# Power attention on one core: ScalarE squares the score tiles of two heads in one instruction

## The chip, the core and the metric

The program runs on one core of a Trainium2 chip. Five engines work in it, each with its own stream of instructions, and they meet only through semaphores: TensorE (PE, its weight loads are PEld), VectorE (DVE), ScalarE (ACT), GpSimd (POOL) and SyncE (SP, here the DMA issues). The metric is the device time of one execution in microseconds; lower is better. Matmul results land in PSUM, which the program calls `bank` (eight banks of 512 float32 columns); everything else lies in SBUF.

## The reference

A layer of three parts on x of 2 x 1024 x 128: half an FFN step with routed experts, attention, half an FFN step again. The change touches the attention alone, whose core is

```
s = q @ k^T                                   # 2 batches, 16 heads, head size 8, T = 1024
s = s - s.mean(-1);  mad = abs(s).mean(-1) + 1e-6;  s = s / mad * score_gain
s = where(causal, s, -1000)
r = maximum(s, 0) ** 4
att = r / (r.sum(-1) + 1e-6);  y = att @ v
```

Scaling by a positive number passes through maximum and the fourth power, so the kernel takes relu and fourth power of the unscaled scores and divides at the end. It needs three sums: of relu(s) over the whole row (for mad), of relu(s)^4 over the causal part (for the denominator), and of relu(s)^4 times v.

## The kernel before

`attention` (from L973) works on 32 heads as 8 **quads** of 4 heads (g = 0 to 3). A quad takes 5 **rounds** (r = 0 to 4). A round handles, for each of the four heads, one or two blocks of 128 rows of the causal triangle, packed so that one tile is 128 x 1024 (128 x 512 in round 4). A step (r, g) is one head in one round; "lower" is the causal part of the block, "upper" the rest of the row. This text writes relu(1,3) for the relu of round 1, head 3, and so on. In each step:

- PE (`fill`, L1074 to L1094) writes the lower scores, then the upper ones, into PSUM banks. `TILE_BANKS` fixes which bank a half tile uses; `wait_bank` waits for whoever last read that bank: DVE's relu, DVE's upper sum, or ACT's upper sum. Read out of that table: lower(2,2) reuses a bank of upper(2,0), lower(3,0) those of upper(2,2), and lower(3,2) those of upper(3,0); ACT reads all three of these uppers. lower(2,3) also reuses the bank of the first half of lower(2,2), which DVE reads.
- DVE takes relu and mask of the lower tile, in two halves of 512 columns, into a tile `Y` (L1182), and sums relu of the upper part for heads 1 and 3 (L1188), except for (2,3).
- ACT sums relu of the upper part for heads 0 and 2 and for (2,3) (L1211, followed by a read of the accumulator), and then squares `Y` into `Z` (L1221). After (1,3) and (3,3) it also takes the square of the square (L1225).
- POOL squares the other `Z` tiles once more (L1249), in the order of the steps.
- PE adds the finished tiles of earlier rounds into one accumulator bank (`add_piece`, L1125), spread over the steps by `plan`. ACT copies that bank out once a quad, between (1,1) and (1,2) (`evacuate`, L1200), and PE may begin the next sums only after that copy.

The order on every engine is the order in which `body` is written: per step, ACT does upper, then square, then perhaps fourth. Semaphores count instructions: `relu_done` (DVE's halves), `square_done` (ACT's squares), `upper_a` and `upper_v` (uppers read), `fourth_p` and `fourth_a`. A square waits for the relu of its own head; POOL's fourth waits for the square of its own head; a relu that reuses a `Y` tile waits for the square that read it, two rounds back.

The `Y` tiles of a round lie side by side in one tile of 4 x 1024 columns (4 x 512 in round 4), and so do the `Z` tiles.

Of the kernel before, what the change touches and what calls it, by code (L numbers as in the profile page):

```python
# [22 lines left out]
ACT = mybir.ActivationFunctionType  # L23

P = 128
B, T, C = 2, 1024, 128
# [13 lines left out]
G = 4  # L40
# [6 lines left out]
NR = len(ROUNDS)  # L47
STEPS = NR * G
# [8 lines left out]
def width(block):  # L57

    return T - block * P


def tile_blocks(r):

    main, extra = ROUNDS[r]
    out = [(main, main * P, main * P)]
    if extra is not None:
        out.append((extra, 0, extra * P))
    return out


def tile_low(r):

    main, extra = ROUNDS[r]
    return 0 if extra is not None else main * P
# [899 lines left out]
def attention(nc, m, sem, q_dram, k_dram, att_dram, store_rest, following):  # L974
# [6 lines left out]
    relus, powers = [wide_tile() for _ in range(2)], [wide_tile() for _ in range(NR - 1)] + [half_tile()]  # L981
    relus = [relus[0], relus[1], relus[0], relus[1], half_tile()]
    Y = lambda r, g: relus[r][:, g, :]
    Z = lambda r, g: powers[r][:, g, :]
    off = lambda r: SPAN if r == NR - 1 else 0
    sums = a.take(SPAN)
    acc = m.bank[:, ACC_BANK * SPAN:(ACC_BANK + 1) * SPAN]

    lower_ready, upper_ready = sem("lower_ready"), sem("upper_ready")
    relu_done, square_done = sem("relu_done"), sem("square_done")  # L990
# [21 lines left out]
    def upper_at(r, g, col):  # L1012

        half = halves(r)[0]
        return bank_of["upper", r, g, half] * SPAN + col - half * SPAN

    def quads(engine, body):


        body(0, 0, 1)  # L1020
        with engine.Fori(0, NQUAD // 2 - 1) as pair:
            body(2 * pair + 1, 1, pair + 1)
            body(2 * pair + 2, 0, pair + 2)
        body(NQUAD - 1, 1, NQUAD // 2)
# [4 lines left out]
    with nc.Block() as block:  # L1029
        @block.sync  # L1030
        def _(sp):
            def store(n):

                sp.wait_ge(sums_out, n)
                for g in range(G):
                    head = att_dram[bass.ds((n - 1) * G + g, 1)].rearrange("h k t -> (h k) t")
                    sp.dma_start(head, sums[32 * g:32 * (g + 1), :]).then_inc(sums_stored, 16)
                sp.wait_ge(sums_stored, 16 * G * n)
                sp.sem_inc(sums_free, 1)

            def body(q, buf, nth):
                if not last_quad(q):
                    if not first_quad(q):
                        sp.wait_ge(upper_ready, q * STEPS)
                    load_quad(nc, m, sp, q_dram, k_dram, q + 1, 1 - buf)
                if not first_quad(q):
                    store(q)

            sp.sem_inc(sums_free, 1)
            sp.wait_ge(m.qk_loaded[0], 16 * LOAD_DMAS)  # L1050
            store_rest(sp)
            sp.wait_ge(m.parts_stored, 16 * 4 * PARTS)
            quads(sp, body)
            merge.load(sp, att_dram)
            sp.wait_ge(sums_out, NQUAD)
            merge.load_last_quad(sp, sums, range(G // 2))
# [109 lines left out]
        @block.vector  # L1166
        def _(dve):
            def body(q, buf, nth):
                for r, g in steps:
                    before = {0: -3, 1: -2, 2: 0, 3: 1, 4: -1}[r]  # L1170
                    if r in (2, 3) or not first_quad(q):
                        dve.wait_ge(relu_summed, q * NR + before + 1)
                        dve.wait_ge(square_done, (q * NR + before) * G + g + 1)
                    if first_quad(q) and (r, g) == (NR - 1, 0):

                        dve.wait_ge(m.parts_stored, 16 * 4 * PARTS)
                    for half in halves(r):
                        dve.wait_ge(lower_ready, q * NRELU + relus_upto(r, g, half))
                        at = bank_of["lower", r, g, half] * SPAN
                        y0 = half * SPAN - off(r)  # L1180
                        mask = masks[:, 0, 0:SPAN] if r == NR - 1 else masks[:, r, half * SPAN:(half + 1) * SPAN]
                        nc.vector.scalar_tensor_tensor(Y(r, g)[:, y0:y0 + SPAN], m.bank[:, at:at + SPAN], 0.0, mask,  # L1182
                                                       ALU.max, ALU.mult).then_inc(relu_done, 1)
                    if by_v(r, g):
                        dve.wait_ge(upper_ready, q * STEPS + r * G + g + 1)
                        for blk, col, seq in tile_blocks(r):
                            src = m.bank[:, upper_at(r, g, col):upper_at(r, g, col) + width(blk)]
                            last = nc.vector.tensor_scalar(src, src, 0.0, 0.0, ALU.max, ALU.add,  # L1188
                                                           accum_out=m.upper[:, blk, bass.ds(q * G + g + N_HEAD, 1)])
                        last.then_inc(upper_v, 1)  # L1190
            quads(dve, body)
            merge.vector(dve)

        @block.scalar
        def _(act):
            def evacuate(n):

                act.wait_ge(power_summed, n * NR)
                act.wait_ge(sums_free, n)
                nc.scalar.activation(sums, acc, ACT.Copy).then_inc(sums_out, 1)  # L1200

            def body(q, buf, nth):
                for r, g in steps:
                    if (r, g) == (1, 2) and not first_quad(q):
                        evacuate(q)
                    n = q * STEPS + r * G + g + 1
                    if by_a(r, g):
                        act.wait_ge(upper_ready, n)
                        for blk, col, seq in tile_blocks(r):
                            src = m.bank[:, upper_at(r, g, col):upper_at(r, g, col) + width(blk)]  # L1210
                            last = nc.scalar.activation(src, src, ACT.Relu,  # L1211
                                                        accum_out=m.upper[:, blk, bass.ds(q * G + g + N_HEAD, 1)])
                        last.then_inc(upper_a, 1)
                    z = Z(r, g)[:, tile_low(r) - off(r):T - off(r)]
                    if not first_quad(q):
                        act.wait_ge(power_summed, (q - 1) * NR + r + 1)
                    elif (r, g) == (NR - 2, 0):

                        act.wait_ge(m.parts_stored, 16 * 4 * PARTS)
                    act.wait_ge(relu_done, q * NRELU + relus_upto(r, g, 1))  # L1220
                    nc.scalar.activation(z, Y(r, g)[:, tile_low(r) - off(r):T - off(r)], ACT.Square)\  # L1221
                        .then_inc(square_done, 1)
                    if sq_a(r, g):
                        act.wait_ge(square_done, n)
                        nc.scalar.activation(z, z, ACT.Square).then_inc(fourth_a, 1)  # L1225
            quads(act, body)
            evacuate(NQUAD)
            act.wait_ge(sums_out, NQUAD)
            merge.load_last_quad(act, sums, range(G // 2, G))
            merge.scalar(act)  # L1230

        @block.gpsimd
        def _(pool):
            def copy_v(q):

                src = m.V[:, bass.ds(q, 1), :, :].rearrange("p q n (g d) -> p (q n) g d", g=G)
                nc.gpsimd.tensor_copy(Vq[:, :, :, HALF_ROWS:HALF_ROWS + D], src).then_inc(vq_ready, 1)

            def body(q, buf, nth):
                for r, g in steps:  # L1240
                    if (r, g) == (1, 0) and not first_quad(q):
                        pool.wait_ge(power_summed, q * NR)
                        copy_v(q)
                    if sq_p(r, g):
                        pool.wait_ge(square_done, q * STEPS + r * G + g + 1)
                        lo = tile_low(r) - off(r)
                        hi = T - off(r)
                        z = Z(r, g)[:, lo:hi]
                        nc.gpsimd.tensor_tensor(z, z, z, ALU.mult).then_inc(fourth_p, 1)  # L1249
            copy_v(0)  # L1250
            quads(pool, body)
# [178 lines left out]
```

## Time and profile before

| | |
|---|---|
| median of 3 runs | 478.63 us (477.25 to 478.65) |
| the profiled execution's own time | 477.65 us |
| its span, first to last instruction | 475.9 us |
| busy over the span: PE / DVE / ACT / POOL | 86% / 83% / 68% / 59% |
| attention, from the first score matmul to ACT's last copy-out | 119.6 to 383.5 us |
| granted TensorE clock over the span, and inside the quads | 0.974, 1.00 |

The shares of busy time over the whole span say little here, since the three parts of the layer have different limits. Within the attention all four compute engines are busy 9 tenths or more of each slice. So the stage has to be read one quad at a time: how long a quad takes, who idles in it, and whom that engine waits for. A quad is measured here from one copy-out (L1200) to the next; the one from 291.34 us is used as the example. In a timeline row the first number is the start, the second the time from there to the end of the group; with a count above one, the instructions of a group follow each other, and each may start before the one ahead of it has fully ended.

### The profile page before, as it was taken

Reading aid. Unit: us, or ns where it says so; the run is one execution under the profiler, and the core shown is the slowest. Engines: PE = TensorE matmul, PEld = TensorE weight load, DVE = VectorE, ACT = ScalarE, POOL = GpSimd, SP = SyncE. Lnnn points to the kernel's source line nnn. Section 1 sums busy time; section 2 is a strip of 40 time slices with the busy share of each in tenths; the row PEclk is TensorE's granted clock in tenths of the full one; section 3 lists DMA queues with packets and bytes.
Section 4 is the critical chain, followed back from the end, with each engine's and each line's share of the span. In section 5 each row is a group of like instructions: output and inputs, shape, how many; then the busy total and the mean of one; then the engine's idle time right before and its main releaser. Section 6 shows DMA issues by size and latency. Waiting matters only on the chain. (4 is left out here: it accounts for less than half of the span.)

```text
span 475.9 us, 13631 instructions
## 1 busy us (share of the span) xinstructions
PE 409.9 (86%) x5040; PEld 192.3 (40%) x5040; DVE 396.4 (83%) x928; ACT 323.8 (68%) x584; POOL 281.0 (59%) x205
## 2 busy tenths in 40 slices
PE   0779999761889999999999999999999875889996
PEld 0323444341244444444444444444444453334442
DVE  5886555886899999999999999999999988675443
ACT  3323222554799999999999999999999704422221
POOL 5960000044689999999999999999999800000000
PEclk9989999987899999999999999999999998899999
DMA  4300000005661504205105032051003100000001
GB/s 117 89 1 0 1 0 0 1 26 106 212 122 40 81 9 78 48 4 100 25 26 87 15 70 55 3 101 25 3 6 80 41 11 0 2 0 22 0 22 44
DMA packets 18140, 19.92 MB, mean 42 GB/s; under 512 B 4808, under 2 KB 10536, under 8 KB 18088
## 3 DMA queue, kind: packets, MB, share of 16 engines
q1 hardware_dynamic: 17736, 19.11, 18.9%
q8 instruction: 38, 0.62, 0.6%
q10 hardware_dynamic: 352, 0.07, 0.1%
q14 instruction: 14, 0.11, 0.1%
HBM read 13.02 MB, written 6.03 MB: 40 GB/s over the span
## 5 line engine op out<-in xcount | busy, mean ns | idle before, releaser
L1249 POOL TENSOR_TENSOR arena<-arena 128x1024 f32<-128x1024 f32 (+1 forms) x144 | 240.7, 1704 | 20.3 <-ACT arena L1221 19.6
L1182 DVE SCALAR_TENSOR_TENSOR arena<-bank,masks 128x512 f32<-128x512 f32 x288 | 179.9, 681 | 8.2 <-PE bank L1088 8.2
L1221 ACT ACTIVATE arena<-arena 128x1024 f32<-128x1024 f32 (+1 forms) x160 | 147.9, 959 | 1.1 <-DVE arena L1182 0.2
L1088 PE MATMUL bank<-Q,K 128*32 128x512 bf16 (+3 forms) x1536 | 96.5, 331 | 23.4 <-DMA K<-k_parts 10.3
L1211 ACT ACTIVATE bank<-bank 128x1024 f32<-128x1024 f32 (+5 forms) x144 | 90.0, 625 | 8.0 <-PE bank L1088 7.4
L1088 PE MATMUL bank<-K,Q 128*32 128x512 bf16 (+3 forms) x1536 | 93.0, 329 | 0.0
L1188 DVE TENSOR_SCALAR_CACHE_REDUCE bank<-bank 128x896 f32<-128x896 f32 (+4 forms) x112 | 83.9, 778 | 0.0
L1125 PE MATMUL bank<-arena,Vq 128*32 128x512 f32 (+3 forms) x768 | 77.0, 486 | 0.0
L624 ACT ACTIVATE arena<-bank 128x512 f32<-128x512 f32 x40 | 23.9, 597 | 75.3 <-PE bank L499 75.3
L1088 PEld LDWEIGHTS bank<-Q,K 128*32 128x32 bf16 x1536 | 37.2, 96 | 89.5 <-issue 22.5
L725 DVE TENSOR_TENSOR arena<-arena,bank 128x512 f32<-128x512 f32 x40 | 27.4, 685 | 41.7 <-PE bank L503 41.6
L1125 PE MATMUL bank<-arena,ones_rows 128*32 128x512 f32 (+3 forms) x640 | 59.4, 464 | 0.0
L1088 PEld LDWEIGHTS bank<-K,Q 128*32 128x32 bf16 x1536 | 39.9, 97 | 28.6 <-DVE arena L1182 6.1
L482 PE MATMUL bank<-arena,WD 128*128 128x512 f32 x80 | 42.4, 612 | 2.8 <-DVE arena L753 2.6
L499 PE MATMUL bank<-xnT,WG 128*128 (+1 forms) x80 | 42.4, 612 | 1.9 <-ACT arena L613 1.9
L953 POOL TENSOR_TENSOR X<-X,bp 128x2048 f32<-128x2048 f32 x1 | 4.5, 4525 | 62.6 <-DVE arena L387 62.6
L503 PE MATMUL bank<-xnT,WU 128*128 (+1 forms) x80 | 41.1, 595 | 0.0
L1125 PEld LDWEIGHTS bank<-arena,Vq 128*32 128x32 f32 x768 | 23.7, 110 | 17.5 <-issue 5.4
L1125 PEld LDWEIGHTS bank<-arena,ones_rows 128*32 128x32 f32 x640 | 20.1, 110 | 18.4 <-issue 11.3
L753 DVE TENSOR_TENSOR arena<-arena,bank 128x512 f32<-128x512 f32 x32 | 22.0, 687 | 5.4 <-PE bank L510 2.2
L1211 ACT ACTIVATION_READ_ACCUMULATOR bank<-bank (+1 forms) x144 | 26.4, 183 | 0.0
L503 PEld LDWEIGHTS bank<-xnT,WU 128*128 128x128 f32 x80 | 15.5, 194 | 19.7 <-issue 18.5
(122 smaller groups left out, 349.1 us busy)
## 6 DMA issues: line engine op xcount, KB each, us to landing
Q<-q_parts SPq DMA_DIRECT2D x24, 192.0 KB
K<-k_parts SPq DMA_DIRECT2D x16, 128.0 KB
att<-arena SPq DMA_DIRECT2D x28, 64.0 KB, 1.6
K<-k_parts SPq DMA_DIRECT2D x8, 192.0 KB
X<-in_L_attn_x SPq DMA_DIRECT2D x4, 256.0 KB, 4.3
K<-k_parts SPq DMA_DIRECT2D x16, 64.0 KB
out_x<-X SPq DMA_DIRECT2D x4, 256.0 KB, 2.3
q_parts<-arena SPq DMA_DIRECT2D x3, 256.0 KB
```

The source lines that it names most:

```text
L482: mm = nc.tensor.matmul(down_ps, m.WD[:, c, :], hid[:, HID[c], :], start=(c == 0), stop=(c == NCH))
L499: nc.tensor.matmul(gate_ps[c % 2], m.WG[:, c * P:(c + 1) * P], x, start=True, stop=True)\
L503: nc.tensor.matmul(up_ps[c % 2], m.WU[:, c * P:(c + 1) * P], x, start=True, stop=True)\
L624: nc.scalar.activation(silu[:, c % 2, :], gate_ps[c % 2], ACT.Silu).then_inc(silu_ready, 1)
L725: nc.vector.tensor_tensor(hid[:, HID[c], :], silu[:, c % 2, :], up_ps[c % 2], ALU.mult)\
L1088: last = nc.tensor.matmul(m.bank[j:j + 32, at + lo:at + hi], left[par][:, g, blk * P + j:blk * P + j + 32], right[par][:, g, s0:s0 + hi - ...
L1125: mm = nc.tensor.matmul(acc[32 * g:32 * (g + 1), at:at + hi - lo], w, src, start=start, stop=stop, skip_group_check=True)
L1182: nc.vector.scalar_tensor_tensor(Y(r, g)[:, y0:y0 + SPAN], m.bank[:, at:at + SPAN], 0.0, mask, ALU.max, ALU.mult).then_inc(relu_done, 1)
L1188: last = nc.vector.tensor_scalar(src, src, 0.0, 0.0, ALU.max, ALU.add, accum_out=m.upper[:, blk, bass.ds(q * G + g + N_HEAD, 1)])
L1211: last = nc.scalar.activation(src, src, ACT.Relu, accum_out=m.upper[:, blk, bass.ds(q * G + g + N_HEAD, 1)])
L1221: nc.scalar.activation(z, Y(r, g)[:, tile_low(r) - off(r):T - off(r)], ACT.Square)\
L1249: nc.gpsimd.tensor_tensor(z, z, z, ALU.mult).then_inc(fourth_p, 1)
```

## The change

ACT no longer squares after every step. On an even head (g = 0, 2) it goes on after the upper sum; on an odd head it squares the tiles of both heads, g - 1 and g, in one instruction of 128 x 2048 (128 x 1024 in round 4). `square_done` then counts pairs, ten per quad where it was twenty, and the waits on it by DVE, ACT and POOL are rewritten to the pair's number. Nothing else differs.

```
+    PAIRS = G // 2
...
-                        dve.wait_ge(square_done, (q * NR + before) * G + g + 1)
+                        dve.wait_ge(square_done, (q * NR + before) * PAIRS + g // 2 + 1)
...
-                    z = Z(r, g)[:, tile_low(r) - off(r):T - off(r)]
+                    if g % 2 == 0:
+                        continue
...
                     act.wait_ge(relu_done, q * NRELU + relus_upto(r, g, 1))
-                    nc.scalar.activation(z, Y(r, g)[:, tile_low(r) - off(r):T - off(r)], ACT.Square)\
+                    nc.scalar.activation(powers[r][:, g - 1:g + 1, :], relus[r][:, g - 1:g + 1, :], ACT.Square)\
                         .then_inc(square_done, 1)
                     if sq_a(r, g):
-                        act.wait_ge(square_done, n)
+                        act.wait_ge(square_done, (q * NR + r) * PAIRS + g // 2 + 1)
+                        z = Z(r, g)
                         nc.scalar.activation(z, z, ACT.Square).then_inc(fourth_a, 1)
...
-                        pool.wait_ge(square_done, q * STEPS + r * G + g + 1)
+                        pool.wait_ge(square_done, (q * NR + r) * PAIRS + g // 2 + 1)
```

ACT's stream in the last quad before, from upper(1,2) to the squares of (2,0) and (2,1). L1211 is an upper sum, L1221 a square, L1225 a square of a square:

```order
L1200 ACTIVATE arena<-bank 128x512 [waits sums_free,power_round_summed]
L1211 ACTIVATE bank,upper<-bank 128x896 [waits upper_ready]
L1211 ACTIVATE bank,upper<-bank 128x128
L1221 ACTIVATE arena<-arena 128x1024 [waits relu_done,power_round_summed] x2
L1225 ACTIVATE arena<-arena 128x1024 [waits square_done]
L1211 ACTIVATE bank,upper<-bank 128x768 [waits upper_ready]
L1211 ACTIVATE bank,upper<-bank 128x256
L1221 ACTIVATE arena<-arena 128x1024 [waits relu_done,power_round_summed] x2
```

The same place on ACT after the change; the lines have moved by one to three, L1223 is now the square:

```order
L1201 ACTIVATE arena<-bank 128x512 [waits sums_free,power_round_summed]
L1212 ACTIVATE bank,upper<-bank 128x896 [waits upper_ready]
L1212 ACTIVATE bank,upper<-bank 128x128
L1223 ACTIVATE arena<-arena 128x2048 [waits relu_done,power_round_summed]
L1228 ACTIVATE arena<-arena 128x1024 [waits square_done]
L1212 ACTIVATE bank,upper<-bank 128x768 [waits upper_ready]
L1212 ACTIVATE bank,upper<-bank 128x256
L1223 ACTIVATE arena<-arena 128x2048 [waits relu_done,power_round_summed]
```

Two squares, of which the first waited for its own head's relu, have become one that waits for the relu of the second head.

ACT's stream in the last quad before, from upper(2,2) to upper(3,0):

```order
L1211 ACTIVATE bank,upper<-bank 128x768 [waits upper_ready]
L1211 ACTIVATE bank,upper<-bank 128x256
L1221 ACTIVATE arena<-arena 128x1024 [waits relu_done,power_round_summed]
L1211 ACTIVATE bank,upper<-bank 128x768 [waits upper_ready]
L1211 ACTIVATE bank,upper<-bank 128x256
L1221 ACTIVATE arena<-arena 128x1024 [waits relu_done,power_round_summed]
L1211 ACTIVATE bank,upper<-bank 128x640 [waits upper_ready]
L1211 ACTIVATE bank,upper<-bank 128x384
```

The same place on ACT after the change:

```order
L1212 ACTIVATE bank,upper<-bank 128x768 [waits upper_ready]
L1212 ACTIVATE bank,upper<-bank 128x256
L1212 ACTIVATE bank,upper<-bank 128x768 [waits upper_ready]
L1212 ACTIVATE bank,upper<-bank 128x256
L1223 ACTIVATE arena<-arena 128x2048 [waits relu_done,power_round_summed]
L1212 ACTIVATE bank,upper<-bank 128x640 [waits upper_ready]
L1212 ACTIVATE bank,upper<-bank 128x384
```

The square of (2,2) has moved behind upper(2,3) and joined the square of (2,3).

## Rows read from the trace of the kernel before

**Rows 1.** Windows of one quad each: length, busy time by engine (instructions), clock, DMA.

```profile
core 0: us, PE busy (x) PEld busy (x) DVE busy (x) ACT busy (x) POOL busy (x), PEclk, DMA share, GB/s
...
291.34:323.30 31.96, 30.53 (x560) 14.36 (x560) 31.51 (x67) 31.80 (x60) 30.38 (x20) 1.00 0.26 48
...
sum 223.75, PE 213.86 PEld 100.55 DVE 220.50 ACT 222.18 POOL 211.63; mean PE 30.55 PEld 14.36 DVE 31.50 ACT 31.74 POOL 30.23
```

**Rows 2.** Timeline of DVE: start, length, line, operation, tiles, shape, count, idle before.

```profile
287.87 2.48 DVE L1182 SCALAR_TENSOR_TENSOR arena<-bank,masks 128x512 f32<-128x512 f32 x4
...
291.52 2.48 DVE L1182 SCALAR_TENSOR_TENSOR arena<-bank,masks 128x512 f32<-128x512 f32 x4
...
298.82 2.48 DVE L1182 SCALAR_TENSOR_TENSOR arena<-bank,masks 128x512 f32<-128x512 f32 x4
301.52 1.29 DVE L1182 SCALAR_TENSOR_TENSOR arena<-bank,masks 128x512 f32<-128x512 f32 x2 [0.22 <-PE bank L1088]
303.04 1.29 DVE L1182 SCALAR_TENSOR_TENSOR arena<-bank,masks 128x512 f32<-128x512 f32 x2 [0.23 <-PE bank L1088]
...
305.50 2.48 DVE L1182 SCALAR_TENSOR_TENSOR arena<-bank,masks 128x512 f32<-128x512 f32 x4
```

**Rows 3.** Timeline of PE in the same quad, same columns.

```profile
292.49 1.68 PE L1125 MATMUL bank<-arena,ones_rows 128*32 128x384 f32 x16
...
297.44 0.61 PE L1088 MATMUL bank<-Q,K 128*32 128x256 bf16 x12
...
299.56 0.40 PE L1088 MATMUL bank<-Q,K 128*32 128x512 bf16 x4 [0.42 <-DVE arena L1182]
...
301.08 0.61 PE L1088 MATMUL bank<-Q,K 128*32 128x128 bf16 x12
...
304.85 0.62 PE L1088 MATMUL bank<-Q,K 128*32 128x128 bf16 x12
```

**Rows 4.** Timeline of PE's weight loads in the same quad.

```profile
297.44 0.23 PEld L1088 LDWEIGHTS bank<-Q,K 128*32 128x32 bf16 x12 [0.73 <-ACT bank L1211]
...
304.85 0.18 PEld L1088 LDWEIGHTS bank<-Q,K 128*32 128x32 bf16 x12 [0.41 <-ACT bank L1211]
```

**Rows 5.** Timeline of ACT in the same quad.

```profile
289.33 2.10 ACT L1221 ACTIVATE arena<-arena 128x1024 f32<-128x1024 f32 x2
291.34 0.58 ACT L1200 ACTIVATE arena<-bank 128x512 f32<-128x512 f32 x1
291.82 0.91 ACT L1211 ACTIVATE bank<-bank 128x896 f32<-128x896 f32 x1
...
293.02 2.06 ACT L1221 ACTIVATE arena<-arena 128x1024 f32<-128x1024 f32 x2
295.12 1.06 ACT L1225 ACTIVATE arena<-arena 128x1024 f32<-128x1024 f32 x1
...
297.20 0.18 ACT L1211 ACTIVATION_READ_ACCUMULATOR bank<-bank  x1
297.29 1.99 ACT L1221 ACTIVATE arena<-arena 128x1024 f32<-128x1024 f32 x2
...
304.61 0.19 ACT L1211 ACTIVATION_READ_ACCUMULATOR bank<-bank  x1
```

**Rows 6.** Groups by shape: line, operation, tiles, shapes, count, busy us, mean ns, idle.

```profile
L1221 ACT ACTIVATE arena<-arena 128x1024 f32<-128x1024 f32 x128 | 129.8, 1045 | 1.1 <-DVE arena L1182 0.2
...
L1221 ACT ACTIVATE arena<-arena 128x512 f32<-128x512 f32 x32 | 18.1, 614 | 0.0
```

**Rows 7.** Timeline of POOL, in the same quad and after the last one.

```profile
298.41 13.01 POOL L1249 TENSOR_TENSOR arena<-arena 128x1024 f32<-128x1024 f32 x7 [0.81 <-ACT arena L1221]
...
376.05 4.08 POOL L1249 TENSOR_TENSOR arena<-arena 128x512 f32<-128x512 f32 x4 [0.66 <-ACT arena L1221]
```

**Rows 8.** Timeline of PE after the last quad: the last fourth powers are added.

```profile
381.77 1.11 PE L1125 MATMUL bank<-arena,Vq 128*32 128x512 f32 x8
```

More of the change, by code:

```diff
@@ L1213, in body @@
                         last.then_inc(upper_a, 1)
-                    z = Z(r, g)[:, tile_low(r) - off(r):T - off(r)]
+                    if g % 2 == 0:
+                        continue
                     if not first_quad(q):
                         act.wait_ge(power_summed, (q - 1) * NR + r + 1)
-                    elif (r, g) == (NR - 2, 0):
+                    elif (r, g) == (NR - 2, 1):
                         act.wait_ge(m.parts_stored, 16 * 4 * PARTS)
                     act.wait_ge(relu_done, q * NRELU + relus_upto(r, g, 1))
-                    nc.scalar.activation(z, Y(r, g)[:, tile_low(r) - off(r):T - off(r)], ACT.Square)\
+                    nc.scalar.activation(powers[r][:, g - 1:g + 1, :], relus[r][:, g - 1:g + 1, :], ACT.Square)\
                         .then_inc(square_done, 1)
                     if sq_a(r, g):
-                        act.wait_ge(square_done, n)
+                        act.wait_ge(square_done, (q * NR + r) * PAIRS + g // 2 + 1)
+                        z = Z(r, g)
                         nc.scalar.activation(z, z, ACT.Square).then_inc(fourth_a, 1)
```

## The prediction

> **What bounds the kernel now.** I read the windows of single quads first, then the timelines of DVE, PE and ACT inside one quad, then who the idle time waits for.
>
> The windows [rows 1] show a quad of 31.96 us in which ACT is busy for 31.80, DVE for 31.51, PE for 30.53 and POOL for 30.38, at full clock. ACT looks like the pacemaker. But a full engine is not yet the one that sets the pace: ACT's work would also look like this if it merely followed somebody just as full. The reader should look at who idles for whom. DVE's 0.45 us of idle time in the quad are two gaps, 0.22 ahead of relu(3,0) at 301.52 and 0.23 ahead of relu(3,1) at 303.04, both for score matmuls of PE [rows 2]. PE in turn is held ahead of 299.56 for 0.42 us by a relu of DVE [rows 3]. So the pace is a give and take of DVE and PE over PSUM banks, with DVE at 31.51 of 31.96 almost a wall: even a free ACT could take away at most 0.45 us per quad.
>
> ACT comes into it at a distance. PE's weight loads for lower(2,2) at 297.44 and for lower(3,2) at 304.85 begin when an upper sum of ACT has freed a bank [rows 4]; those uppers, (2,0) and (3,0), end with the accumulator reads at 297.20 and 304.61, that is at 297.38 and 304.80 [rows 5], 0.05 to 0.06 us before PE starts [rows 3]. ACT is just in time there, with no slack at the bank itself; what slack there is lies behind it.
>
> And ACT follows DVE closely in round 1. The four halves of relu(1,0) and (1,1) end at 287.87 + 2.48 = 290.35 and those of (1,2) and (1,3) at 291.52 + 2.48 = 294.00 [rows 2]. ACT squares (1,0) from 289.33 and (1,2) from 293.02, each about 1 us before the relu of the odd head is done [rows 5]. That is exactly what the change forbids.
>
> **The price of a pair.** No instruction of 128x2048 on ACT stands in the trace. A square of 1024 columns takes 1.045 us and one of 512 takes 0.614 [rows 6], so 512 columns cost 0.431 and 2048 should take 1.045 + 0.862 = 1.91. Two single squares that follow each other without a wait take 1.99 together (those from 297.29) [rows 5]; the second adds 0.95 and the next instruction starts 1.90 after the first. A pair would take about 1.90 and let the next start after 1.80: 0.10 less than two singles. From above, it can cost 1.99, nothing saved. From below, the pure slope without any start cost, 2048 x 0.842 ns = 1.72, saves 0.27. I take 1.90, the value that the two shapes give; the shapes lie on both sides of a start cost, so the ends are unlikely.
>
> **What it removes.** Ten starts of a square per quad at 0.10 each, 0.95 to 1.0 us of ACT's 31.80. By the first section none of this is on the path: DVE and PE wait for each other, and ACT's saving becomes idle time unless it frees a bank that is waited for.
>
> **What it adds: a wait for the second relu.** Behind a waiting square everything in ACT's stream stands still: the copy-out, the next uppers, the fourth power. Step by step from round 1:
>
> 1. The pair of (1,0) and (1,1) starts at 290.35 + 0.04 and the copy-out 1.80 later, at 292.19 instead of 291.34. Upper(1,2) then ends by about 293.9 (copy-out and upper take 1.68 up to 293.02 before), so it is just ready when relu(1,3) ends. PE's sums of round 0, which need the copy-out and begin at 292.49 [rows 3], begin at about 292.83. These 0.34 us are swallowed by the later stop of step 3.
> 2. The pair of (1,2) and (1,3) starts at 294.04 and ends at 295.94. Before, the second single ended at 293.02 + 2.06 = 295.08 [rows 5]. The fourth power of (1,3), which was started at 295.12, and with it upper(2,0) come 0.85 us later; the bank is freed at 298.23 and lower(2,2) starts at 298.30 instead of 297.44.
> 3. PE has 0.42 us of idle time ahead of 299.56 [rows 3] that swallows half of this; lower(3,0), for which DVE already waits, comes at most 0.44 us later.
> 4. ACT now gains 0.10 on the pair of round 2 heads 0 and 1 and 0.10 on that of heads 2 and 3. Upper(3,0) frees its bank 0.65 us later, lower(3,2) starts at 305.50 instead of 304.85. A lower tile reaches DVE 0.44 us after PE starts it (301.08 to 301.52, where DVE waited for it [rows 2, 3]), so it is ready at 305.94. DVE takes it up at 305.50 now [rows 2]: 0.20 us of slack before, 0.44 us of delay after. This is the same delay as in step 3, taken at a second place, and not a further one, since the delay of relu(3,0) already moves DVE.
> 5. From relu(3,2) to relu(1,3) of the next quad DVE has no gap: its idle time of the quad lies in the two gaps ahead of it [rows 1, 2]. It cannot catch up, the next pair of round 1 waits for the later relu, and the circle closes. A quad takes about 32.4 us instead of 31.97.
>
> All eight quads hold one such place, so 8 x 0.45 = 3.6 us. The profiled execution took 477.65, which gives 481.25; its time lies 0.98 below the median of 478.63, on which the runs agree (two of three at 478.6), so on the median it is 482.2. With a pair at 1.99 the bank of upper(3,0) comes 0.95 later, 0.75 after the slack: 6.0 us in all. With 1.72 it comes 0.14 later, inside the slack, and lower(2,2) comes 0.68 later, of which 0.26 is left: 2.1 us.
>
> **What else moves, at nothing.** POOL's fourth of an even head starts up to 1 us later, as its square ends with the pair. POOL has 1.58 us of idle time per quad [rows 1], in gaps such as the 0.81 ahead of 298.41 [rows 7]. Worked on from the pairs of round 2, its work of round 3 ends about 2 us later and that of round 4 about 1.4 later, and by the next round 1 it has caught up. At the end of the attention its last tile is done at 376.05 + 4.08 = 380.13 and PE takes it up at 381.77 [rows 7, 8]: 1.64 us of cover. DVE's waits on a square two rounds back have many microseconds.
>
> **Rivals.**
>
> *ACT sets the pace, and the change is faster.* For it: ACT is busy in 31.80 of 31.96 us, and PE's two loads start on ACT's release. Against it: in a quad ACT never stops DVE, and the loads lie behind ACT's following of DVE in round 1. If the late start cost nothing and the saving of 0.95 us reached PE, DVE's 0.45 us of gaps would go and no more: 8 x 0.45 = 3.6 us less, 475.0. It decides if the squares of round 1 don't start earlier than the odd relu's end, which rows 2 and 5 deny. [...] The trace says that ACT is full and yet in the way of PE at two banks.
>
> *No change.* The late uppers are hidden in slack that I count too low. For it: idle time of PE put down to ACT is next to nothing in a quad, and a weight load that waits is mostly hidden behind the matmul ahead of it. It needs 0.65 us of slack at lower(3,2), where rows show 0.20, and 0.85 at lower(2,2), where they show 0.42. Time 478.6.
>
> *Slower, by POOL as well.* If POOL's lateness does not heal within a quad, PE's fourth sums wait and the loss is more than the bank alone. At the end of attention it would take more than the 1.64 us of cover. I price it as a further 0.3 us per quad, the gap between POOL's lateness of about 2 us and this cover: 484.6. Against it are the 1.58 us of idle time.
>
> **How the numbers follow.** A measurement of this kernel can tell 0.3%, 1.4 us, from no change. I give the loss at the two banks 0.68 (480.7 to 484.6 by the bounds, 482.2 likeliest), the larger loss by POOL 0.07, no change 0.14, faster 0.11. The slower cases hold 0.75, and all their bounds lie over 480.1, so slower by over 0.3% is 0.75, within 0.3% is 0.14, faster 0.11. The range from 478.5 to 484.6 leaves out the faster case, half of no change and a little at the top, 0.2 together.
>
> **What would show it.** In the changed profile a quad, from one copy-out to the next, should be about 32.4 us. ACT should be busy for about 30.8 us and idle for 1.6, in waits of its squares for DVE's relu ahead of the pairs of round 1 and of heads 2 and 3 in round 0; before it had none there. The pair should take 1.90. DVE's gaps should grow from 0.45 to about 0.9 us per quad and lie ahead of relu(3,0) and relu(3,2), and PE should stop ahead of lower(2,2) and lower(3,2) for ACT's upper sum. I am wrong if the quad stays at 31.97 although the squares wait (there was more slack), if ACT does not wait for relu (it had a longer lag behind DVE than I read), or if the gaps of DVE lie elsewhere, in round 1 or 4 above all (POOL, or the copy-out, is late).

## The result and the profile after

The changed kernel takes 483.16 us (median of 4 runs, 482.38 to 483.94) against 478.28 for the kernel before on the same chip (4 runs, 477.25 to 478.65): a ratio of 1.0106, 95% interval 1.0082 to 1.013. It is slower, by 4.9 us. The profiled execution took 482.38 us with a span of 480.4; before it was 477.65 and 475.9.

The windows of the changed kernel, one quad each from copy-out to copy-out; the first row is the quad that answers to the one of [rows 1], the last row the sum and mean of six quads:

```profile
core 0: us, PE busy (x) PEld busy (x) DVE busy (x) ACT busy (x) POOL busy (x), PEclk, DMA share, GB/s
...
294.92:327.36 32.44, 30.71 (x568) 14.84 (x560) 31.74 (x66) 31.17 (x50) 30.38 (x20) 1.00 0.26 47
...
sum 194.76, PE 184.46 PEld 89.11 DVE 190.58 ACT 187.01 POOL 182.21; mean PE 30.74 PEld 14.85 DVE 31.76 ACT 31.17 POOL 30.37
```

ACT is busy for 0.63 us less per quad than before (31.80 to 31.17), and the quad is 0.48 longer (31.96 to 32.44). The engine that was given time now stands idle for 1.27 us per quad, where it had 0.16. The forecast was 30.8 busy and 1.6 idle, so ACT is relieved by less than the 0.95 to 1.0 us that were put down for ten starts; no run takes this apart.

ACT's timeline in that quad and the end of the one ahead of it, to set beside [rows 5]:

```profile
289.57 1.91 ACT L1223 ACTIVATE arena<-arena 128x2048 f32<-128x2048 f32 x1 [0.60 <-DVE arena L1183]
...
293.11 1.91 ACT L1223 ACTIVATE arena<-arena 128x2048 f32<-128x2048 f32 x1 [0.42 <-DVE arena L1183]
294.92 0.58 ACT L1201 ACTIVATE arena<-bank 128x512 f32<-128x512 f32 x1
...
296.52 0.18 ACT L1212 ACTIVATION_READ_ACCUMULATOR bank<-bank  x1
296.75 1.91 ACT L1223 ACTIVATE arena<-arena 128x2048 f32<-128x2048 f32 x1
298.70 1.06 ACT L1228 ACTIVATE arena<-arena 128x1024 f32<-128x1024 f32 x1
...
300.78 0.18 ACT L1212 ACTIVATION_READ_ACCUMULATOR bank<-bank  x1
...
308.01 0.18 ACT L1212 ACTIVATION_READ_ACCUMULATOR bank<-bank  x1
```

The squares of heads 2 and 3 in round 0 (289.57) and of heads 0 and 1 in round 1 (293.11) stop ACT for DVE's relu. The pair of (1,2) and (1,3) at 296.75 starts 0.03 us after relu(1,3) ends, at 294.24 + 2.48 = 296.72 in the next view. ACT, held by the two stops ahead, has only just finished upper(1,2) by then, at 296.52 + 0.18 = 296.70, so this pair hardly waits any more. Behind it the uppers (2,0) and (3,0) end at 300.96 and 308.19. No single square is left; by shape a pair costs what the prediction took, 1.908 us against 1.90:

```profile
L1223 ACT ACTIVATE arena<-arena 128x2048 f32<-128x2048 f32 x64 | 122.1, 1908 | 11.0 <-DVE arena L1183 9.7
L1223 ACT ACTIVATE arena<-arena 128x1024 f32<-128x1024 f32 x16 | 16.6, 1040 | 0.0
```

DVE's timeline from round 1 on, to set beside [rows 2]; the first two rows are relu of heads 0 and 1 and of heads 2 and 3 in round 1:

```profile
290.59 2.48 DVE L1183 SCALAR_TENSOR_TENSOR arena<-bank,masks 128x512 f32<-128x512 f32 x4
...
294.24 2.48 DVE L1183 SCALAR_TENSOR_TENSOR arena<-bank,masks 128x512 f32<-128x512 f32 x4
...
299.34 1.29 DVE L1183 SCALAR_TENSOR_TENSOR arena<-bank,masks 128x512 f32<-128x512 f32 x2 [0.17 <-PE bank L1089]
...
304.50 1.29 DVE L1183 SCALAR_TENSOR_TENSOR arena<-bank,masks 128x512 f32<-128x512 f32 x2 [0.23 <-PE bank L1089]
306.02 1.29 DVE L1183 SCALAR_TENSOR_TENSOR arena<-bank,masks 128x512 f32<-128x512 f32 x2 [0.22 <-PE bank L1089]
...
308.48 0.14 DVE L1189 DVE_READ_ACCUMULATOR bank<-bank  x1
308.70 2.48 DVE L1183 SCALAR_TENSOR_TENSOR arena<-bank,masks 128x512 f32<-128x512 f32 x4
```

Two gaps are new: 0.17 ahead of relu(2,1), and ahead of relu(3,2) the 0.08 us from 308.62 to 308.70, where before DVE went from one to the next with an overlap. DVE's gaps add up to 0.17 + 0.23 + 0.22 + 0.08 = 0.70 us per quad, where about 0.9 was forecast, and the one ahead of relu(2,1) was not forecast. PE in the same quad, to set beside [rows 3]:

```profile
295.64 1.71 PE L1126 MATMUL bank<-arena,ones_rows 128*32 128x384 f32 x16 [0.26 <-DVE arena L1183]
...
301.01 0.62 PE L1089 MATMUL bank<-Q,K 128*32 128x256 bf16 x12 [0.20 <-ACT bank L1212]
...
304.06 0.61 PE L1089 MATMUL bank<-Q,K 128*32 128x128 bf16 x12
...
308.24 0.62 PE L1089 MATMUL bank<-Q,K 128*32 128x128 bf16 x12 [0.55 <-ACT bank L1212]
```

PE now stops ahead of lower(2,2) (301.01) and lower(3,2) (308.24) until ACT's upper sum has freed a bank, 0.05 us after the two ends above. Over the whole execution these waits add up to

```profile
PEld bank L1089 <- ACT bank L1212: 28.6, 47, 1.6
...
ACT arena L1223 <- DVE arena L1183: 9.7, 20, 0.6
...
PE bank L1089 <- ACT bank L1212: 7.2, 19, 0.7
```

(us in total, times, longest). PE's own stops for banks that ACT frees are the 7.2 us; the weight loads' waits for them, 28.6 here, were 18.4 before.

### The profile page after: what moved, and what is told of

The parts are those of the page before. It is cut to its first block and busy times, and to the rows that moved or that the text cites. A ratio compares the mean times of both kernels' runs of the same rounds, so it can differ in the third digit from the quotient of the medians.

```text
span 480.4 us, 13413 instructions
## 1 busy us (share of the span) xinstructions
PE 410.5 (85%) x5032; PEld 196.4 (41%) x5040; DVE 399.0 (83%) x928; ACT 318.3 (66%) x504; POOL 281.2 (59%) x205
## 5 line engine op out<-in xcount | busy, mean ns | idle before, releaser
L1223 ACT ACTIVATE arena<-arena 128x2048 f32<-128x2048 f32 (+1 forms) x80 | 138.8, 1735 | 11.0 <-DVE arena L1183 9.7
L1089 PEld LDWEIGHTS bank<-Q,K 128*32 128x32 bf16 x1536 | 38.2, 96 | 89.9 <-ACT bank L1212 28.6
L1089 PEld LDWEIGHTS bank<-K,Q 128*32 128x32 bf16 x1536 | 41.5, 97 | 26.6 <-DVE arena L1183 6.1
L1126 PEld LDWEIGHTS bank<-arena,Vq 128*32 128x32 f32 x768 | 25.1, 110 | 17.4 <-issue 5.4
L503 PEld LDWEIGHTS bank<-xnT,WU 128*128 128x128 f32 x80 | 15.3, 192 | 19.6 <-issue 18.4
```

The costliest lines, as they stand in the source:

```text
L503: nc.tensor.matmul(up_ps[c % 2], m.WU[:, c * P:(c + 1) * P], x, start=True, stop=True)\
L1089: last = nc.tensor.matmul(m.bank[j:j + 32, at + lo:at + hi], left[par][:, g, blk * P + j:blk * P + j + 32], right[par][:, g, s0:s0 + hi - ...
L1126: mm = nc.tensor.matmul(acc[32 * g:32 * (g + 1), at:at + hi - lo], w, src, start=start, stop=stop, skip_group_check=True)
L1223: nc.scalar.activation(powers[r][:, g - 1:g + 1, :], relus[r][:, g - 1:g + 1, :], ACT.Square)\
```

## The experiments

The theory under test: the wait for the second relu in round 1 holds ACT, the banks that ACT frees come late, and the delay reaches DVE. Each experiment's quad is read from ACT's copy-outs, and each ratio is to the kernel before, run beside it. An undisturbed quad is one of the first five between copy-outs without the stray stop of PE that the last section tells of; the sixth is left out, as it is up to 0.17 us longer than the others in every kernel here, the two of the change among them. The edits e1, e2, e4 to e8 and e10 are written with a list `PAIRED` of (round, pair of heads): a pair in the list is squared in one instruction as in the change, any other head by itself as before, and the waits count accordingly:

```
+                    if in_pair(r, g) and g % 2 == 0:
+                        continue
+                    heads = slice(g - 1, g + 1) if in_pair(r, g) else slice(g, g + 1)
+                    nc.scalar.activation(powers[r][:, heads, :], relus[r][:, heads, :], ACT.Square)
```

### Round 1 undone, and round 1 alone

```
e1: PAIRED = [(0, 0), (0, 1), (2, 0), (2, 1), (3, 0), (3, 1), (4, 0), (4, 1)]
e2: PAIRED = [(1, 0), (1, 1)]
```

> The changed kernel with single squares again in round 1 and pairs in rounds 0, 2, 3 and 4. Theory A (the loss is the wait of the round 1 pairs for the odd head's relu, handed on through upper(2,0) and upper(3,0) to PE): the fourth power of (1,3) starts as before, or up to 0.35 us later by the pair of (0,2) and (0,3); minus 0.10 per pair of round 2 this is inside the slack of 0.42 and 0.20 us at the two banks, so a quad of 31.97 to 32.05 us and a time of 478.3 to 479.0. Rival B (the loss is the late copy-out, which holds PE's sums): the copy-out is at most 0.4 late, a quad of 31.97 to 32.2. Rival C (the loss is POOL, which gets its squares two at a time): the pairs of rounds 0, 2, 3 and 4 still come in twos, so a quad of 32.3 or more and 481 or more.

> Pairs in round 1 alone, single squares elsewhere. Theory A: upper(2,0) is 0.85 us late as in the changed kernel, and upper(3,0) too, since the two pairs of round 2 no longer give 0.10 back each; less the slack of 0.20 that is 0.65 us per quad: a quad of 32.6 us and about 483.5, slower than the changed kernel. Rival B: the copy-out is as late as in the changed kernel, so the same quad of 32.44 and 482.5 to 483. Rival C: only two of ten pairs are left for POOL, so most of the loss goes: a quad of 32.1 and under 480.

Without the pairs of round 1 the time is 480.62 us, a ratio of 1.0029 (1.0011 to 1.0047), and undisturbed quads take 31.99 us. The quads are as expected; the time is not, since 478.3 to 479.0 was expected and 0.3% is left that the undisturbed quads don't show. With the pairs of round 1 alone it is 483.58, 1.0102 (1.0067 to 1.0137), and quads take 32.65, as expected. So in the quads two of the ten pairs hold nearly the whole loss; the other eight give 0.2 us per quad of it back (32.65 to 32.44). E1 still has the wait of 0.60 us ahead of the pair of heads 2 and 3 in round 0, so that one costs next to nothing. In e2 ACT waits 0.8 us ahead of the first pair of round 1:

```profile
261.23 1.91 ACT L1232 ACTIVATE arena<-arena 128x2048 f32<-128x2048 f32 x1 [0.80 <-DVE arena L1191]
```

### The wait without the pair

```
e4: PAIRED = [];  act.wait_ge(relu_done, q * NRELU + relus_upto(r, g | 1, 1))
e5: PAIRED = [];  act.wait_ge(relu_done, q * NRELU + relus_upto(r, g | (r == 1), 1))
```

> The kernel before with its twenty single squares, of which each of an even head also waits for the relu of the odd head: the wait of the change without its longer instruction and without what it saves. Theory A: two singles after the wait end 0.95 us later than before and nothing is given back in round 2, so 0.95 - 0.20 = 0.75 us per quad: a quad of 32.7 and about 484.3, slower than the changed kernel by 1.2 to 2. If the loss came from the long instruction or its late completion (rival C in part), the singles hand each tile to POOL as it is done: a quad below 32.3 and under 481.

> Twenty single squares, and only in round 1 the square of an even head also waits for the relu of the odd head. The earlier run with this wait in every round came out at 33.16 us a quad, where 32.7 was expected; its trace shows one more wait, in round 2, where the square of (2,2) waits for relu(2,3) ahead of upper(2,3) in ACT's stream. Theory A: without that wait the 0.95 us of round 1, less the slack of 0.20, are left: a quad of 32.7 us and 484 to 485. If the 33.16 came from something else than round 2 (a rival: singles after a wait cost more than their length), the quad stays over 33.

In e4 every single square waits for the odd head's relu: 488.19 us, 1.0187 (1.0157 to 1.0218), quads of 33.14 to 33.18 where 32.7 was expected. This expectation failed, and ACT's and PE's timelines say where. ACT in e4, then PE in e4:

```profile
308.71 1.06 ACT L1232 ACTIVATE arena<-arena 128x1024 f32<-128x1024 f32 x1 [0.28 <-DVE arena L1191]
```

```profile
311.02 0.40 PE L1097 MATMUL bank<-Q,K 128*32 128x512 bf16 x4 [0.63 <-ACT bank L1220]
```

The single square of (2,2) stands ahead of upper(2,3) in ACT's order, and in e4 it waits for relu(2,3); upper(2,3) and its bank come late, and PE stops there for 0.63 us. In the changed kernel the square has moved behind upper(2,3), so it has no such wait. In e5 the added wait stands in round 1 alone: 484.94 us, 1.0128 (1.0103 to 1.0152), quads of 32.75, as expected. Thus the wait by itself, with no pair anywhere, loses 0.79 us per quad. Against e5, e2 shows what the two pairs of round 1 give when the wait is there anyway: 32.75 to 32.65, 0.10.

### The copy-out moved ahead

```
e3: -  if (r, g) == (1, 2) and not first_quad(q):   +  if (r, g) == (1, 1) and not first_quad(q):
```

> The changed kernel (all pairs) with the copy-out moved ahead of the pair of (1,0) and (1,1), into the time in which that pair waits for relu(1,1). The copy-out then lies about 2.4 us earlier and costs ACT nothing. Theory A: the pair of (1,2) and (1,3) still can't start before relu(1,3), so the quad stays at 32.4 (32.35 to 32.45), the time at 482.5 to 483.2; only DVE's gap of 0.17 us ahead of the second relu of round 2 goes, and is found again ahead of round 3. Rival B: the quad falls to 31.97 to 32.1 and the time to 478.5 to 479.5. Rival C: no change, as A.

483.88 us (482.5 to 483.2 was expected), 1.009 (1.0062 to 1.0119), quads of 32.44 to 32.46 as expected: nothing is gained. The late copy-out is not the cause. PE in e3, one quad:

```profile
236.53 0.62 PE L1097 MATMUL bank<-Q,K 128*32 128x256 bf16 x12 [0.68 <-ACT bank L1220]
243.75 0.62 PE L1097 MATMUL bank<-Q,K 128*32 128x128 bf16 x12 [0.56 <-ACT bank L1220]
```

With the sums early, PE stops 0.68 us instead of 0.20 ahead of lower(2,2), and 0.56 ahead of lower(3,2) as in the changed kernel. The time that the early copy-out saved has become a longer wait for ACT's bank. ACT in the same quad comes to the pair of (1,2) and (1,3) early, and waits for relu(1,3) itself, which ends at 229.75 + 2.48 = 232.23:

```profile
232.26 1.92 ACT L1232 ACTIVATE arena<-arena 128x2048 f32<-128x2048 f32 x1 [0.49 <-DVE arena L1191]
```

Relu(3,0) and relu(3,2) start at 240.01 and 244.21, 7.78 and 11.98 us behind that end, as in the changed kernel. So the wait for relu(1,3) is enough for the loss. In the changed kernel ACT's lateness from the pairs ahead reaches the same point (296.70 against 296.72); whether the wait for relu(1,1) alone would cost as much was not tested.

### An upper sum moved from DVE to ACT

ACT idles for 1.27 us per quad in the changed kernel and DVE for 0.70, so upper(4,3) was given to ACT.

```
upper_by_vector: g % 2 == 1 and (r, g) not in [(2, 3), (4, 3)]
e6: PAIRED = all ten
e7: PAIRED = [(0, 0), (2, 0), (2, 1), (3, 0), (3, 1), (4, 0), (4, 1)]
e8: PAIRED = []
```

> The changed kernel (all ten pairs) with the upper sum of (4,3) moved from DVE to ACT, that is 0.61 us per quad off DVE's stream between relu(3,2) and relu(1,3). Theory A says that a quad is the circle relu(1,3), pair, fourth, uppers, lower(3,2), relu(3,2) and then DVE alone back to relu(1,3); the last part gets shorter by 0.61, so a quad of 32.44 - 0.61 = 31.83 us, if no other wait takes over, and 477.5 to 479. A rival, in which ACT's or PE's whole work sets the 32.44, expects 32.4 to 33.0, since ACT gets 0.61 more to do and PE the same.

> Pairs only where ACT doesn't wait for them (all of rounds 2, 3 and 4, and heads 0 and 1 of round 0), singles in round 1 and for heads 2 and 3 of round 0, and the upper sum of (4,3) moved from DVE to ACT. Theory A: round 1 is as before, the pairs of round 2 give back 0.20 us before upper(3,0), DVE has 0.61 us less per quad; the slack ahead of relu(3,2) and the gaps of PE let 0.25 of it through: a quad of 31.7 us and about 476.5, faster than before by 0.3 to 0.6%. Rival: ACT's saved time is worth nothing anywhere, the quad is 31.97 or more and the time not under 478.

> Twenty single squares as before and the upper sum of (4,3) moved from DVE to ACT: what the move is worth without any time saved on ACT. ACT's work per quad is then 31.64 + 0.61 = 32.25 us (31.80 busy less some 0.16 of waits in it), more than the quad of 31.97, so a quad of 32.2 to 32.4 and 480.5 to 482, slower than before, if ACT's time counts once DVE has less to do. If ACT's work is not the limit even then, 31.7 and 476.5, as with the pairs.

| | median us | expected | ratio (95%) | quad us | expected |
|---|---|---|---|---|---|
| e6 | 487.41 | 477.5 to 479 | 1.0179 (1.0158 to 1.02) | 32.72 | 31.83 |
| e7 | 482.55 | 476.5 | 1.0082 (1.006 to 1.0104) | 32.26 | 31.7 |
| e8 | 482.61 | 480.5 to 482 | 1.0065 (1.0041 to 1.0088) | 32.38 | 32.2 to 32.4 |

Two expectations of a gain failed; e8's quad is as expected, its time a little over. DVE's timeline in e6, round 0 of the next quad, then PE's there:

```profile
318.30 1.29 DVE L1191 SCALAR_TENSOR_TENSOR arena<-bank,masks 128x512 f32<-128x512 f32 x2 [0.43 <-PE bank L1097]
...
322.13 1.29 DVE L1191 SCALAR_TENSOR_TENSOR arena<-bank,masks 128x512 f32<-128x512 f32 x2 [0.20 <-PE bank L1097]
```

```profile
320.17 0.40 PE L1097 MATMUL bank<-Q,K 128*32 128x512 bf16 x4 [0.40 <-ACT bank L1220]
```

DVE gives away about 0.6 us of work in round 4 and idles 0.43 + 0.20 = 0.63 us for PE right behind it. Its way from the start of relu(3,2) (309.86) to the end of the next relu(1,3) (330.60) takes 20.74 us, which is 0.28 more than the 20.46 of the changed kernel and all that the quad grew by; beyond their idle time, the stops also cost DVE the overlap with the instruction ahead. From lower(3,2) to round 0 PE runs nearly without a gap, so it arrives together with DVE: a faster DVE only meets PE. PE in turn waits 0.40 us for an upper sum, which ACT now reads later. ACT's idle time could not be cashed in this way. In e8 ACT is busy for 32.23 of 32.38 us: the quad grew by 0.42 as ACT's work grew by 0.43, which is what was expected if ACT's time counts once DVE has less to do. E7, which saves ACT some of that, has quads 0.12 shorter; the two medians don't differ.

### The square behind the next upper sums

The square of (2,2) and (2,3) stands ahead of upper(3,0) in ACT's order. Here it goes behind it:

```
+                    if (r, g) == (2, 3):
+                        continue
+                    for rr, gg in ([(2, 3)] if (r, g) == (3, 0) else []) + ([(r, g)] if g % 2 else []):
+                        ...  # the square of gg - 1 and gg in round rr
```

> The changed kernel with every pair kept; only in ACT's order the square of heads 2 and 3 of round 2 stands behind the upper halves of heads 0 and 1 of round 3 instead of ahead of them. Theory (the wait of round 1 costs by way of the bank that the lower half of heads 2 and 3 of round 3 waits for): in the changed kernel relu(3,0) comes 0.26 us later behind relu(1,3) than before and relu(3,2) 0.48 later; with the upper halves 1.8 us earlier the second place goes and the first is left, so quads of about 32.2 us and 480.5 to 481.5 us. GpSimd gets heads 2 and 3 of round 2 about 1.2 us later, which can give 0.1 to 0.2 per quad back. Rival (the whole delay is made at the lower half of heads 0 and 1 of round 3, or earlier): quads of 32.44 us as in the changed kernel, 483.

483.35 us, 1.01 (1.0074 to 1.0127), undisturbed quads of 32.44: the time of the changed kernel, which the rival had set, and not the gain that the theory expected. But the rival's path, a delay made whole at lower(3,0) or earlier, is not what DVE shows. DVE's timeline in e9, a quad whose relu(1,3) ends at 260.94 + 2.48 = 263.42, then PE's:

```profile
260.94 2.48 DVE L1183 SCALAR_TENSOR_TENSOR arena<-bank,masks 128x512 f32<-128x512 f32 x4
...
271.21 1.29 DVE L1183 SCALAR_TENSOR_TENSOR arena<-bank,masks 128x512 f32<-128x512 f32 x2 [0.23 <-PE bank L1089]
...
275.18 2.48 DVE L1183 SCALAR_TENSOR_TENSOR arena<-bank,masks 128x512 f32<-128x512 f32 x4
...
282.44 2.69 DVE L1183 SCALAR_TENSOR_TENSOR arena<-bank,masks 128x512 f32<-128x512 f32 x4
```

```profile
278.10 0.40 PE L1089 MATMUL bank<-K,Q 128*32 128x512 bf16 x4 [0.37 <-ACT bank L1212]
```

Its local half came true: relu(3,2) starts 11.76 us after relu(1,3) ends, where it was 308.70 - 296.72 = 11.98 in the changed kernel, and PE's stop ahead of lower(3,2) is gone. But two pairs now stand between upper(3,0) and upper(3,2), PE stops 0.37 us ahead of upper(4,0) at 278.10 for the bank of upper(3,2), and the four relu halves of heads 0 and 1 in round 0 stretch from 2.48 to 2.69. The 0.22 us gained are lost again 0.21 later. So lower(3,2) is the place where the changed kernel shows the loss, and not the only one that would take it.

### Pairs only where ACT showed no wait

```
e10: PAIRED = [(0, 0), (2, 0), (2, 1), (3, 0), (3, 1), (4, 0), (4, 1)]
```

> Pairs only where ACT's trace shows no wait ahead of one: rounds 2, 3 and 4, and heads 0 and 1 of round 0; single squares in round 1 and for heads 2 and 3 of round 0. Theory (the wait in round 1 is the whole loss, and ACT's time saved by the other pairs is worth nothing since DVE sets the pace): quads of 31.97 us, 478 to 479.3, within 0.3% of before. Rival (ACT's 0.7 us saved per quad is worth something once no pair waits): below 477.5 us, quads under 31.85. Rival (also pairs without a wait lose, by later banks): quads of 32.05 to 32.25 us, 479.5 to 481.

479.12 us, 1.0024 (1.0006 to 1.0042). Two quads of e10:

```profile
226.89:258.88 31.99, 30.39 (x560) 14.65 (x560) 31.54 (x67) 31.43 (x53) 30.39 (x20) 1.00 0.24 47
...
290.87:323.21 32.34, 30.66 (x560) 16.24 (x560) 31.63 (x67) 31.44 (x53) 30.38 (x20) 1.00 0.26 47
```

The time and the undisturbed quads are as the theory expected. The loss is gone from these quads, and nothing is won: ACT has 0.4 us less to do per quad than before and the quad is 0.03 longer. The time still lies 0.24% over the kernel before, with an interval that leaves out equality. The rival that ACT's saved time is worth something once no pair waits is denied, and so, in these quads, is the one by which such pairs lose too (32.05 us or more). The second row holds a stray stop of PE, told of at the end. ACT does wait in e10, in round 2, where the lateness of the changed kernel had hidden it:

```profile
265.22 1.91 ACT L1232 ACTIVATE arena<-arena 128x2048 f32<-128x2048 f32 x1 [0.30 <-DVE arena L1191]
```

This wait costs nothing that the quad shows, so a wait alone is not the harm; the one of round 1 is. No version here beats the kernel before.

## Why the prediction was right

The forecast was slower, 482.2 us in 478.5 to 484.6; 483.16 came. Both relu(1,3) and the copy-out recur once a quad, so the steps are measured from the end of relu(1,3), 294.00 before and 296.72 after.

1. *The copy-out.* Forecast 0.85 late behind relu(1,1), and PE's sums 0.34 late, swallowed later. Relu(1,1) ends at 290.35 before and at 293.07 after; the copy-out follows 0.99 and 1.85 us later, so it is 0.86 late. The sums start 2.14 and 2.57 behind it, 0.43 late. They are not swallowed unseen: DVE has the new gap of 0.17 ahead of relu(2,1). But e3, which takes this delay away, gains nothing, so the step is right in what it costs.
2. *Upper(2,0) and lower(2,2).* Forecast 0.85 late. The fourth power starts 1.12 before and 1.98 after; lower(2,2) 3.44 and 4.29. Both are 0.85 to 0.86 late.
3. *The 0.42 us of PE.* Relu(3,0) was to be at most 0.44 late. It starts 7.52 before and 7.78 after, 0.26 late. So 0.59 of the 0.85 us was swallowed here, more than the 0.42 that the row shows as PE's idle time. The bound held, but the slack was read too low: where nothing waits, a group of PE starts some 0.17 us before the one ahead of it ends by the rows (299.79 against 299.56 + 0.40), and 0.42 + 0.17 = 0.59. From the start of lower(2,3) to that of upper(2,3) PE takes 1.04 us before, with the stop, and 0.45 after, without it; the rows stand below this list.
4. *Upper(3,0) and lower(3,2).* Forecast 0.65 late at the bank and 0.44 at DVE. Lower(3,2) starts 10.85 before and 11.52 after, 0.67 late; relu(3,2) 11.50 and 11.98, 0.48 late. This is the place where the loss is decided in this kernel, not step 3, which leaves only 0.26. E9 qualifies it: with this place relieved, the bank of upper(3,2) takes the loss over.
5. *No catching up.* From relu(3,2) to relu(1,3) of the next quad it is 31.96 - 11.50 = 20.46 us before and 32.44 - 11.98 = 20.46 after. Right.

PE at lower(2,3) and upper(2,3), before (to set beside 299.56 of [rows 3]) and after:

```profile
298.75 0.39 PE L1088 MATMUL bank<-Q,K 128*32 128x256 bf16 x8
...
299.79 0.61 PE L1088 MATMUL bank<-K,Q 128*32 128x256 bf16 x12
```

```profile
302.32 0.62 PE L1089 MATMUL bank<-Q,K 128*32 128x256 bf16 x12
302.77 0.61 PE L1089 MATMUL bank<-K,Q 128*32 128x256 bf16 x12
```

The size is a little low: 0.48 per quad instead of 0.45, and from the first score matmul to the last copy-out 263.30 us before and 267.37 after, so 4.07 against the forecast 3.6. Six full quads took 191.82 and 194.81, 2.99 of it; the last of them, 32.59, lost 0.58. The stretch ahead of the first copy-out lost 1.25, and the one behind the last of the six quads gave 0.17 back. The span grew by 4.5, since the attention also began 0.39 later in this execution, at a wait for K that the change does not touch. The rest up to the 4.9 of the medians is within the runs' scatter.

The wait in round 1 is the cause by itself: e5 has it without any pair and loses 0.79 per quad against 31.96; e2 has it with two pairs and loses 0.69; the changed kernel has it with ten and loses 0.48; e1 and e10 do not have it and lose 0.03. On the way from ACT's late upper sums to DVE the timelines agree with the forecast step by step, but no run isolates one bank: e3 and e9 show that relieving one place leaves the loss.

*The rivals.* That ACT sets the pace is denied by e1 and e10. No change at all would have needed 0.65 us of slack at lower(3,2); there was 0.19 (0.67 late on PE, 0.48 on DVE). POOL in the changed kernel, in the quad and at the end, to set beside [rows 7]:

```profile
302.84 3.74 POOL L1252 TENSOR_TENSOR arena<-arena 128x1024 f32<-128x1024 f32 x2 [1.48 <-ACT arena L1223]
307.06 20.85 POOL L1252 TENSOR_TENSOR arena<-arena 128x1024 f32<-128x1024 f32 x13 [0.48 <-ACT arena L1223]
...
372.08 13.53 POOL L1252 TENSOR_TENSOR arena<-arena 128x1024 f32<-128x1024 f32 x9 [0.47 <-ACT arena L1223]
```

Its idle time is now one gap of 1.48 and one of 0.48 us ahead of the pairs of round 2, and then it runs for 20.85 us without a stop: it catches up within the quad, as forecast. At the end it is done at 385.61, and PE takes the tile up at 386.23 (before: 380.13 and 381.77, [rows 8]). The cover of 1.64 us has shrunk to 0.62 and has held.

*Grouping and breaking up.* The Trainium skill (Perfetto Trace Analysis, Optimizing Scalar/DVE Operations) says that grouping into larger operations can improve throughput if the engine is saturated. That did not come true here: ACT, busy for 99% of a quad, was relieved by 0.63 us per quad and the kernel lost 1%. Of engines that are not saturated but cause bubbles on others, the same section of the Trainium skill says that breaking up instructions may let work be completed sooner. The changed kernel agrees: ACT is busy there for 31.17 of 32.44 us and stops PE, and e1, which breaks two pairs per quad up into four squares again, takes 31.99.

## What to carry to other kernels

A merged instruction waits for the last of its inputs, and everything behind it in its engine's order waits as well; before merging, list what stands behind it and who waits for that, here an upper sum that frees a PSUM bank two rounds later. An engine that is busy for 99% may only be following another: look at whom the others idle for, and whether the merged inputs are ready when the first of them is consumed now. A delay that an in-order engine carries was not removed here by relieving the one place where it showed (e3, e9); it went to the next bank that this engine frees. And the idle time in a row of PE is less than the slack there where the groups of its matmuls overlap: here 0.42 for 0.59.

## What the runs showed that was not expected

One product of DVE at the tail takes longer than before. DVE's timeline of the changed kernel after the last quad:

```profile
383.57 1.14 DVE L1369 TENSOR_TENSOR low<-low 128x256 f32<-128x256 f32 x1
384.74 1.15 DVE L1370 TENSOR_TENSOR low<-low 128x256 f32<-128x256 f32 x1
```

Before, the first of these took 1.14 us too (from 379.27) and the second 0.42. POOL's last tile ended at 380.13 before, ahead of the second one (380.45), and at 385.61 after, behind it. The second product costs 0.73 us more; that POOL's work causes it is read from this coincidence in both traces and was not tested. The Trainium skill (GPSIMD Engine Reference, Key points) says that GpSimd shares its SBUF interfaces with VectorE and contends with VectorE's instructions of two SBUF inputs, which is what these two products are; the trace agrees, with 1.15 us beside 0.42. What was lost there had been made up by the end of the execution: from the start of the last copy-out to the end of the span it is 93.0 us both before and after.

In seven of the ten experiments (e1, e3, e4, e5, e8, e9, e10) the profiled execution holds one stop of PE for which the trace names no releaser, 0.19 to 1.07 us, among the score matmuls of round 1. This is PE in e9:

```profile
294.60 0.39 PE L1089 MATMUL bank<-Q,K 128*32 128x512 bf16 x1 [0.62 <-issue]
```

It falls into the fifth of the quads between copy-outs, in e8 into the third, which begins at about 230 us. That quad is 0.25 to 0.46 us longer than the others in e1, e8, e9 and e10, and no longer in e3, e4 and e5. The kernel before and the changed kernel show none within their quads. It can be part of the 0.2 to 0.3% by which e1 and e10 lie over the kernel before; what it is stays open.
